# A graph network kernel: parts of a product taken into earlier stretches, rings of four for stores, the opening reordered

**Profile.** One profiled execution on the slowest core, in us unless ns is written; L12 is line 12 of the kernel. 1 busy time (PEld: TensorE's weight loads), 2 busy tenths in 40 slices (PEclk: granted clock), 3 DMA queues, 4 the chain that ended last, 5 costly groups with the idle time before them and its releaser, 6 DMA issues. The chain is left out here.

```text
span 7484.1 us, 107155 instructions
## 1 busy us (share of the span) xinstructions
PE 5228.1 (70%) x20515; PEld 2968.0 (40%) x20515; DVE 4244.8 (57%) x11933; ACT 2038.3 (27%) x4740; POOL 4607.0 (62%) x4338
## 2 busy tenths in 40 slices
PE   0265555555648888877765999677399977747997
PEld 0143343434435555544442444344144433323333
DVE  1244444444435555545556666344666659988998
ACT  0122222222223333323321222344122224421111
POOL 0377777777756666657752555777155567733555
PEclk9688888888879999988887999898699989978999
DMA  7444444444436666649972445677144559944554
GB/s 313 60 102 100 98 95 100 99 99 100 96 105 187 181 178 175 177 135 294 299 240 85 151 158 161 203 249 248 64 146 155 160 182 297 298 140 127 155 162 135
DMA packets 829284, 1217.86 MB, mean 163 GB/s; under 512 B 179424, under 2 KB 381126, under 8 KB 826847
## 3 DMA queue, kind: packets, MB, share of 16 engines
q1 hardware_dynamic: 520197, 734.30, 31.5%
q0 software_dynamic: 181984, 248.06, 15.8%
q10 hardware_dynamic: 127008, 234.48, 8.5%
HBM read 703.84 MB, written 560.34 MB: 169 GB/s over the span
## 5 line engine op out<-in xcount | busy, mean ns | idle before, releaser
L1718 POOL DMA_INDIRECT src_rows_g<-x_rows,gidx_g x1176 | 1230.6, 1046 | 389.2 <-issue 338.9
L2202 POOL DMA_INDIRECT x_rows<-rows_n,sidx_n x784 | 797.5, 1017 | 869.3 <-ACT node_scores L2277 527.6
L2233 PE MATMUL p_sum_n<-scaled_n,gat_f 128*128 128x512 f32 x2352 | 1085.8, 605 | 0.0
L757 POOL DMA_INDIRECT sums_out<-rev_rows,ridx x392 | 642.5, 1639 | 228.0 <-issue 149.7
L2316 DVE TENSOR_TENSOR scaled_n<-difference_n,p_wide_n 128x512 f32<-128x512 f32 x1176 | 726.8, 679 | 38.2 <-DMA difference_n<-differences 26.8
L2233 PEld LDWEIGHTS p_sum_n<-scaled_n,gat_f 128*128 128x128 f32 x2352 | 459.3, 195 | 586.9 <-issue 579.1
L2202 POOL DMA_INDIRECT out<-normal_n,sidx_n x392 | 385.4, 983 | 464.2 <-DVE normal_n L1173 367.8
L1408 POOL DMA_INDIRECT slot_rows<-new_rows,places x392 | 396.2, 1011 | 249.5 <-DVE places L1564 115.7
L2218 PE MATMUL p_wide_n<-pieces_n,sel 12*128 12x512 bf16 x1176 | 391.9, 386 | 220.4 <-DMA pieces_n<-pieces_table 133.2
L2267 ACT ACTIVATE new_t_n<-sums_t_n,bias_cols 128x512 f32<-128x512 f32 x294 | 212.1, 722 | 1222.7 <-DVE sums_t_n L2337 1222.7
L958 DVE TENSOR_TENSOR hidden<-hid,b_edge 128x256 f32<-128x256 f32 x392 | 166.5, 425 | 662.0 <-PE hid L850 662.0
(11 more groups left out here) (323 smaller groups left out, 10473.6 us busy)
## 6 DMA issues: line engine op xcount, KB each, us to landing
alone_in_g<-x_first_t SPq DMA_DIRECT2D x294, 256.0 KB
differences<-difference_g ACTq DMA_DIRECT2D x294, 256.0 KB
difference_n<-differences SPq DMA_DIRECT2D x294, 256.0 KB
ends_t_n<-nodes_t SPq DMA_DIRECT2D x294, 256.0 KB, 3.3
x_rows<-alone_rows_g ACTq DMA_DIRECT2D x196, 272.0 KB
hidden_before_t<-hid_cols SPq DMA_DIRECT2D x98, 512.0 KB, 3.7
hidden_before<-hidden_before_t SPq DMA_DIRECT2D x98, 512.0 KB, 3.9
nodes_t<-ends_next_n ACTq DMA_DIRECT2D x196, 256.0 KB
```

The lines of the kernel that those rows point to most:

```text
L757: pool.indirect_dma_start(sums_out[:, :], bass.IndirectOffsetOnAxis(ap=ridx[:, half, k:k + 1], axis=0), rev_rows[:, half, k, :], None, com ...
L1718: pool.indirect_dma_start(rows[:, slot, c, :], None, x_rows[:, :], bass.IndirectOffsetOnAxis(ap=gidx[:, slot, c:c + 1], axis=0)).then_inc( ...
L2202: pool.indirect_dma_start(table[:, :], bass.IndirectOffsetOnAxis(ap=sidx[:, slot, c:c + 1], axis=0), normal[:, slot, c, :] if last else ro ...
L2233: mm = nc.tensor.matmul(p_sum[place][:, :], s.gat_f[:, layer, h * D:(h + 1) * D], scaled[:, place, h, :], start=False, stop=h == HEADS - 1)
```

**Old kernel.**

| what, of the kernel before | us |
|---|---|
| span of the profiled execution | 7484.1 |
| first window with the work of gathering, layers 0, 1, 2 (from) | about 3345, 4725, 6100 |
| weighing, layers 0, 1, 2 (from, until) | 4000 to 4710, 5395 to 6095, 6775 to 7460 |
| weighing layer 0, 4050 to 4650: PE busy by 75 us windows | 71.3 to 73.4 |
| the same: product of differences L2316, mean of one, four a block | 0.679 |
| the same: scan L2337, mean of one, one a block | 1.272 |
| the same: bias and relu L2267 on ScalarE, one a block | 0.721 |
| the same: masking L2308, one a block | 0.691 |
| the same, busy in 600 us and 86 blocks: L2316, L2337, L2308 | 212.6, 109.4, 59.4 |
| gathering layer 0, 3375 to 3825: DMA share, POOL busy in 75 us | 0.90 to 0.97, 57.6 to 58.5 |
| gathering layer 2, 6150 to 6600: DVE, POOL busy in 75 us | 69.0 to 70.3, 57.9 to 58.2 |

**Reference program.**

```python
# message pass: hidden layer over both ends of an edge, both directions, summed at the nodes
agg = _propagate(node_states, from_idx, to_idx, msg_W1, ...) + _propagate(node_states, to_idx, from_idx, rev_W1, ...)
h = relu(concat([agg, node_states]) @ upd_W1 + upd_b1)
x = layernorm(x + node_states + h @ upd_W2 + upd_b2)
# three layers, src and dst with self loops
for i in range(3):
    h = (x @ W[i]).reshape(n, 4, -1)
    e = leaky_relu((h * a_src).sum(-1)[src] + (h * a_dst).sum(-1)[dst], 0.2)
    ex = exp(e - segment_max(e, dst)[dst])
    alpha = ex / segment_sum(ex, dst)[dst]
    y = segment_sum(alpha[:, :, None] * h[src], dst).mean(axis=1) + b[i]
    x = y + y @ skip_W[i] + skip_b[i]          # relu except in the last layer
out = layernorm(x_before + x)
```

**Change tried.**

- The opening issues the loads of edges and weights first. The clearing of tables goes from SyncE's queue to ScalarE's and waits for the weights; the table `slot_rows` is no longer cleared, it is now the first part of `sums_in`. Neighbouring keys across partitions come from two small products with shift matrices instead of trips through HBM.
- In layers 0 and 1 the own part (`minus_w` times the ends) is multiplied in the gathering stretch, copied by ScalarE and stored (256 KB a block). Layer 0 stored the ends before, layer 1 stored nothing of the kind. The weighing stretch loads it and VectorE adds it (`joined`) ahead of the scan; TensorE has four products a block there, not five. In layer 0's gathering, `p_node` has one bank and not two.
- In the weighing stretches `rows`, `ends_next`, `sidx` and `normal` have rings of four.
- In layer 2 the final scaling of four 128x128 tiles a block goes from VectorE to ScalarE (`centre`), after one small new operation on VectorE (`spread_of`), in the gathering and in the weighing stretch.

```diff
-def zero_tables(nc, first, late):
+def zero_tables(nc, s, tables):
...
-            @block.sync
-            def _(sp):
-                sp.wait_ge(q.cleared, 1)
-                for sem, tables in ((stored, first), (late_stored, late)):
...
+            @block.scalar
+            def _(act):
+                nonlocal count
+                act.wait_ge(q.cleared, 1)
+                act.wait_ge(s.weights_loaded, 16 * s.weight_loads)
...
+def between_partitions(nc, pe, s, shifted, edge_cols):
+    nc.tensor.matmul(shifted[:, 0:1], s.down[:, :], edge_cols[:, 0:1], start=True, stop=True)
+    return nc.tensor.matmul(shifted[:, 1:2], s.up[:, :], edge_cols[:, 1:2], start=True, stop=True)
...
+def spread_of(nc, q, dve, moments, rstd, shift, n, place):
+    v = nc.vector
+    dve.wait_ge(q.rstd_ready, n + 1)
+    v.reciprocal(rstd[:, place, :], rstd[:, place, :]).then_inc(q.inverted, 1)
+    dve.wait_ge(q.inverted, n + 1)
+    if begun(n - 2):
+        dve.wait_ge(q.normed, 4 * (n - 1))
+    v.scalar_tensor_tensor(shift[:, place, :], moments[:, place, :, 0], -1.0, rstd[:, place, :], ALU.mult, ALU.mult
+                           ).then_inc(q.shifted, 1)
...
+def centre(nc, q, act, rows, to, rstd, shift, n, place):
+    act.wait_ge(q.shifted, n + 1)
+    for c in range(4):
+        nc.scalar.activation(to[:, c, 0:D], rows[:, c, :], ACT.Identity, bias=shift[:, place, c:c + 1],
+                             scale=rstd[:, place, c:c + 1]).then_inc(q.normed, 1)
...
(gathering, PE)
+                    if not last and live(j):
+                        if first:
+                            pe.wait_ge(q.masked, j + 1)
...
+                        nc.tensor.matmul(p_own[:, :], s.minus_w[:, layer, :], ends_t[:, slot % 2 if first else slot, :],
+                                         start=True, stop=True).then_inc(q.own_ready, 1)
...
(gathering, ACT)
-                        if first:
-                            act.dma_start(block_rows(nodes_t, block_at(n)), ends_t[:, place, :]
+                        if not last:
+                            act.wait_ge(q.own_kept, n + 1)
+                            act.dma_start(block_rows(own_parts, block_at(n)), own_part[:, place, :]
...
+                        nc.scalar.copy(own_part[:, slot % 2, :], p_own[:, :]).then_inc(q.own_kept, 1)
...
(weighing)
-        ends_next = sb("ends_next", [P, 2, BLOCK])
-        rows = sb("rows", [P, 2, 4, RW])
-        sidx = sb("sidx", [P, 2, 4], I32)
+        ends_next = sb("ends_next", [P, RING, BLOCK])
+        rows = sb("rows", [P, RING, 4, RW])
+        sidx = sb("sidx", [P, RING, 4], I32)
...
-                        if begun(n - 2):
-                            dve.wait_ge(stored[place], 32 * (n - place))
-                            dve.wait_ge(ends_stored[place], 8 * (n - place))
+                        if begun(n - RING):
+                            landed(dve, stored, n - RING, place, 4)
+                            landed(dve, ends_stored, n - RING, place, 1)
...
-                        normalise(nc, q, dve, total[:, place], normal[:, place], moments, rstd, n, place)
+                        spread_of(nc, q, dve, moments, rstd, shift, n, place)
...
+                        if not last:
+                            landed(dve, nodes_loaded, n, (ring - 1) % RING, 1)
+                            if begun(n - 2):
+                                dve.wait_ge(q.scanned, n - 1)
+                            v.tensor_tensor(joined[:, place, :], ends_t[:, (ring - 1) % RING, :], p_sum[place][:, :], ALU.add
+                                            ).then_inc(q.joined, 1)
+                            dve.wait_ge(q.joined, n + 1)
...
(build)
-    slot_rows = dram("slot_rows", (SLOTS, RW))
+    slot_rows = sums_in[0:SLOTS, :]
...
-        make_constants(nc, s)
...
-            sums_zeroed = later.enter_context(zero_tables(nc, (sums_out, sums_in[SLOTS:ROWS, :]), (slot_rows,)))
-            load_weights(nc, s, w)
...
+                load_edges(nc, s, src, dst)
+                combine = opening.enter_context(load_weights(nc, s, w))
+                make_constants(nc, s)
+                sums_zeroed = opening.enter_context(zero_tables(nc, s, (sums_out, sums_in[SLOTS:ROWS, :])))
...
+                plan_segments(nc, s, slot_plan, goes_table)
+                combine()
+                sums_zeroed()
```

More of the change, by code:

```diff
@@ L109, in _ @@
             nc.gpsimd.memset(s.sel_f[:, :, :], 1.0).then_inc(q.filled, 1)
-            pool.wait_ge(q.filled, 10)
+            nc.gpsimd.memset(s.down[:, :], 0.0).then_inc(q.filled, 1)
+            nc.gpsimd.memset(s.up[:, :], 0.0).then_inc(q.filled, 1)
+            pool.wait_ge(q.filled, 12)
+            for shift, base in ((s.down, 1), (s.up, -1)):
+                nc.gpsimd.affine_select(out=shift[:, :], in_=shift[:, :], compare_op=ALU.not_equal, fill=1.0,
+                                        base=base, pattern=[[-1, P]], channel_multiplier=1)
             nc.gpsimd.affine_select(out=s.ident[:, :], in_=s.ident[:, :], compare_op=ALU.not_equal, fill=1.0,
@@ L158, in _ @@
                 nc.vector.memset(zeros[:, :], 0.0).then_inc(q.cleared, 1)
-            @block.sync
-            def _(sp):
-                sp.wait_ge(q.cleared, 1)
-                for sem, tables in ((stored, first), (late_stored, late)):
[L164 to L170, removed]
+            @block.scalar
[3 more added lines that the diff above has]
+                act.wait_ge(s.weights_loaded, 16 * s.weight_loads)
+                for table in tables:
+                    rows = table.rearrange("(p r) w -> p (r w)", p=P)
+                    width = rows.shape[1]
+                    for c in range(0, width, part * W):
+                        n_cols = min(part * W, width - c)
+                        act.dma_start(rows[:, c:c + n_cols], zeros[:, 0:n_cols]).then_inc(stored, 16)
+                        count = count + 1
         def first_done():
             with phase(nc, "zeroed") as (block, q):
-                @block.sync
-                def _(sp):
-                    sp.wait_ge(stored, 16 * counts[stored])
+                @block.scalar
+                def _(act):
+                    act.wait_ge(stored, 16 * count)
         yield first_done
[L179 to L183, removed]
+    nc.clear_and_free_semaphores([stored])
     nc.all_engine_barrier()
+def between_partitions(nc, pe, s, shifted, edge_cols):
+    nc.tensor.matmul(shifted[:, 0:1], s.down[:, :], edge_cols[:, 0:1], start=True, stop=True)
+    return nc.tensor.matmul(shifted[:, 1:2], s.up[:, :], edge_cols[:, 1:2], start=True, stop=True)
 def load_edges(nc, s, src, dst):
@@ L360, in _, with reload_pairs @@
                 pool.wait_ge(stored[half], ITERS * 64)
-def reload_pairs(nc, s, table):
-    with phase(nc, "reload", "loaded") as (block, q):
+def reload_pairs(nc, s, name, table):
+    with phase(nc, f"reload_{name}", "loaded") as (block, q):
         @block.sync
@@ L376, in sb @@
             return ctx.enter_context(nc.sbuf_tensor(name, shape, dt))
-        before = sb("order_before", [P, T, 2], I32)
         key = sb("order_key", [P, T])
-        key_before = sb("order_key_before", [P, T])
+        rise = sb("order_rise", [P, T])
+        edge_cols = sb("order_edge_cols", [P, 2])
         least = sb("order_least", [P, 1])
         least_row = sb("order_least_row", [1, 2])
+        shifted = ctx.enter_context(nc.psum_tensor("order_shifted", [P, 512], F32))
         row = ctx.enter_context(nc.psum_tensor("order_row", [P, 512], F32))
[L384 to L393, removed]
+        with phase(nc, "order", "step", "cols_ready", "shifted", "least_ready", "turned") as (block, q):
             @block.vector
@@ L438, in sb @@
             return ctx.enter_context(nc.sbuf_tensor(name, shape, dt))
-        before = sb("before", [P, T, 2], I32)
-        after = sb("after", [P, T, 2], I32)
         key = sb("key", [P, T], F32)
-        key_before = sb("key_before", [P, T], F32)
-        key_after = sb("key_after", [P, T], F32)
+        edge_cols = sb("edge_cols", [P, 2], F32)
+        beside = sb("beside", [P, 2], F32)
         first = sb("first", [P, T], F32)
@@ L461, in _ @@
             def _(sp):
[L462 to L471, removed]
                 sp.wait_ge(q.linear, 4)
@@ L489, in _ @@
                 dve.wait_ge(q.numbered, 2)
-                v.memset(before[:, :, :], -1).then_inc(q.padded, 1)
-                v.memset(after[:, :, :], -1).then_inc(q.padded, 1)
-                dve.wait_ge(q.loaded, 80)
                 steps = Steps(dve, q.step)
                 steps.then(v.tensor_copy(key[:, :], s.pairs[:, :, 0]))
-                steps.then(v.tensor_copy(key_before[:, :], before[:, :, 0]))
-                steps.then(v.tensor_copy(key_after[:, :], after[:, :, 0]))
+                steps.wait()
+                v.tensor_scalar(edge_cols[:, 0:1], key[:, T - 1:T], 1.0, None, ALU.add).then_inc(q.cols_ready, 1)
```

(104 more changed lines are left out.)

115 lines of the change are left out of this document (61 added, 54 removed).

**Predicted.** It took TensorE, then VectorE, to bound weighing 0 and 1, TensorE weighing 2 after the change, and GpSimd's issuing gathering. 7487 - 140 (opening) - 133 (weighing 0, 1) - 36 (weighing 2) + 14 (gathering) = 7192 us, range 7110 to 7290.

**After the run.** New time over old: 0.9495, so faster.

The kernel after takes 7104.12 us (median of 4 runs, 7087.28 to 7116.5) against 7481.07 us for the kernel before (4 runs, 7473.26 to 7487.08). The ratio is 0.9495, with a 95% interval of 0.9472 to 0.9518. The profiled execution of the kernel after took 7116.5 us, with a span of 7114.8 us.

A forecast was written before the change was run, and what follows sets the result against it.

The forecast's parts named there:

- sum for VectorE's pace: Weighing, layers 0 and 1: VectorE becomes the limit at 6.3 us a block instead of 6.98, saving 133 us.
- The term for weighing 2: Weighing, layer 2: scaling leaves VectorE, TensorE then binds at about 6.55 us a block against 6.92, saving 36 us.
- The opening, 140 us less: Program start: only one table's clearing stays beside planning, first gather at about 130 us instead of 276, saving 140 us.
- TensorE as the limit of weighing 0 and 1 before the change, busy 96%: Weighing, layers 0 and 1, before: TensorE busy 96% at 6.98 us a block; one product less brings it to some 5.9.
- Gathering, 14 us more: Three gathering stretches: GpSimd's issuing paces them at 5.36 us a block; the new product fits closely, 14 us lost.
- Message pass and update, no change forecast: Message pass and update: a difference of 0 us was forecast.

**Why the prediction missed its range.**

The step that failed is the sum for VectorE's pace in the weighing stretches of layers 0 and 1 after the change: 6.3 us a block were forecast, its list takes 5.78 us from start to start. That made the term 80 us too small. The term for weighing 2 was 38 us too small; 27 us more lost in gathering and 22 us in the message pass than forecast hid part of both, and a total only 6 us below the range is in so far luck.

Of the 369 us between the two profiled executions 213 come from weighing 0 and 1, 146 from the opening and 74 from weighing 2; the rest of the program gave some 64 back. The main cause of the gain in weighing 0 and 1 is that the rings of four opened a round that two-deep stores had closed; only then did the product taken off TensorE bring anything. The timeline of the kernel before shows one turn of it, within weighing 0 (start us, us, engine, line, with what released it):

```profile
4212.35 0.17 DVE L2306 COPY sidx_n<-slot_plan_sb 128x4 int32 x1 [2.25 <-DMA x_rows<-rows_n,sidx_n]
...
4215.51 1.27 DVE L2337 TENSOR_TENSOR_SCAN sums_t_n<-goes_n,sums_t_n,p_sum_n 128x512 f32<-128x512 bf16 x1
...
4216.95 0.72 ACT L2267 ACTIVATE new_t_n<-sums_t_n,bias_cols 128x512 f32<-128x512 f32 x1 [5.37 <-DVE sums_t_n L2337]
...
4218.18 0.21 ACT L2277 COPY node_scores<-p_rows_n 128x16 f32 x1
...
4219.29 1.20 POOL L2202 DMA_INDIRECT x_rows<-rows_n,sidx_n  x1 [1.97 <-DVE sidx_n L2306]
...
4223.38 0.98 POOL L2202 DMA_INDIRECT x_rows<-rows_n,sidx_n  x1 [0.31 <-issue]
...
4226.28 0.28 DVE L2306 COPY sidx_n<-slot_plan_sb 128x4 int32 x1 [3.07 <-DMA x_rows<-rows_n,sidx_n]
```

VectorE is let go at 4212.35, masks, scales four tiles and ends a scan at 4216.78. ScalarE adds the bias to that block and, behind it in its list, copies the rows of the block before, until 4218.39. GpSimd starts four scatters from 4219.29 to 4224.36. (Its row names VectorE's `sidx_n`, the copy of 4218.87, since that ended last; but that copy is for the next block. The copy that these scatters need was made at 4212.35, and they start 0.90 us behind ScalarE's, as the scatters of 4205.16 do behind the copies that end at 4204.26.) They land, and at 4226.28 VectorE may begin the block two further on. That is 13.93 us for two blocks, 6.97 a block, and the kernel ran at 6.98. TensorE isn't on that path. Waiting three blocks back makes the same round, with the join's 0.7 us, 14.6 us over three blocks or 4.9 us each, less than VectorE needs for its own list, and the wait should no longer bind. The measured times bear this out. With the product moved but the stores awaited two back, the two stretches took 754.2 and 756.5 us: the join lengthens the round by 0.7 us in two blocks, 0.35 times 98 is 34 us, and 37 to 38 were measured. Awaited three back they took 611.2 and 613.6 us. The estimate of 4.9 us leaves something out: VectorE still waited 19.0 us of 300 for the scatter there, so the landings came later than it says, though not late enough to lengthen a block.

From the last scatter's end to VectorE's release pass 1.9 us. The Trainium skill, DMA: Bandwidth & Descriptors, section Anatomy of one DMA — SWDGE (gpsimd) path, puts most of a transfer's fixed cost of about 2 us into the confirmation of the last write; the trace agrees in size, and it doesn't show the parts.

In the kernel after, the list of VectorE is what closes, as the timeline shows for one block:

```profile
4198.73 0.69 DVE L2373 SCALAR_TENSOR_TENSOR ends_next_n<-goes_n,new_t_n 128x512 f32<-128x512 bf16 x1 [0.73 <-ACT new_t_n L2332]
4199.33 2.47 DVE L2381 TENSOR_TENSOR scaled_n<-difference_n,p_wide_n 128x512 f32<-128x512 f32 x4
4201.73 0.68 DVE L2401 TENSOR_TENSOR joined_n<-ends_t_n,p_sum_n 128x512 f32<-128x512 f32 x1
4202.44 1.28 DVE L2409 TENSOR_TENSOR_SCAN sums_t_n<-goes_n,sums_t_n,joined_n 128x512 f32<-128x512 bf16 x1
4203.64 0.14 DVE L2371 COPY sidx_n<-slot_plan_sb 128x4 int32 x1
...
4203.76 0.72 ACT L2332 ACTIVATE new_t_n<-sums_t_n,bias_cols 128x512 f32<-128x512 f32 x1 [4.34 <-DVE sums_t_n L2409]
...
4204.51 0.69 DVE L2373 SCALAR_TENSOR_TENSOR ends_next_n<-goes_n,new_t_n 128x512 f32<-128x512 bf16 x1 [0.73 <-ACT new_t_n L2332]
```

From start to start: masking 0.60, four scalings 2.40, join 0.71, scan 1.20, and 0.87 until the bias is there, 5.78 us together. Each operation starts 0.07 to 0.09 us before the one ahead of it has ended, except behind the join, on which the scan waits. The Trainium skill, Perfetto Trace Analysis, section Optimizing Scalar/DVE Operations, says that the write-acknowledgement part of a VectorE instruction overlaps with the next one; the trace agrees, with 2.40 us from start to start for 2.47 us shown.

GpSimd is a rival for this limit: it waits for nobody either, and between 4050 and 4425 its scatters and their issue gaps fill 376.7 us of 375. The trace speaks against it. VectorE waits for no scatter, and its operations are shown as long as in the kernel before (scaling 680 ns for 679, masking 692 for 691), so GpSimd holds it up nowhere. Nor does GpSimd fall behind, as an engine that sets the pace would until the four buffers are full: between ScalarE's last copy of a block and its first scatter lie 1.16 to 1.17 us in 28 blocks on end and 2.44 to 2.45 us in the next 66. For the second kind:

```profile
4204.99 0.21 ACT L2342 COPY node_scores<-p_rows_n 128x16 f32 x1
...
4207.65 0.98 POOL L2260 DMA_INDIRECT x_rows<-rows_n,sidx_n  x1 [0.30 <-issue]
```

Its single scatters vary instead, from 0.98 to 1.36 us within a block, 1148 ns in the mean where 1017 were shown before; why is not shown. No run made VectorE's list shorter, so how much a shorter one would bring before GpSimd is the limit stays open.

Point by point:

- **The opening, 140 us less.** It became 146.3 us shorter. The clearing of 27 MB stands from 52 to about 120 us and the first gather at 129.8 us, where 130 was forecast. Right in size, and the clearing ends ahead of the gather as forecast; no run separates what each of the three changes to the opening brings.
- **TensorE as the limit of weighing 0 and 1 before the change, busy 96%.** Wrong. With one product a block fewer and nothing else changed the kernel before kept 716.2 and 710.5 us there. Its busy share was no measure of its work: 236 matmuls were shown for 71.92 us there, and with the rings of four alone 262 of the same fill 75.00 us, at 6.34 us a block.
- **VectorE as the limit after it, at 6.3 us a block.** The engine was right by the timeline above, and TensorE is ruled out: without a head's product the stretches stayed at 609.2 and 611.9 us. The size was not: this is the step that failed. The forecast summed shown durations, put 0.95 us for the bias and 0.2 us for semaphores, 6.3 together. Measured were 5.78 from start to start. From first to last scatter the pace of a stretch went from 6.90 to 5.82 us a block (676.0 and 570.1 us for 98), 1.08 us less where 0.68 was forecast; 0.40 us in 2 times 98 blocks is 78 us, which is what this term (133 forecast, 212.9 measured) fell short by.
- **What brings that gain.** The forecast let the product and the rings add up without asking which does what. Measured for a stretch of about 718 us: rings alone about 55 us less, product alone 37 us more, both 106 us less. The product alone costs through the join that takes its place: leaving out a product without a join changed the kernel before by at most 9 us. First the round had to open; then TensorE with five products was next, at 6.34 us a block; then VectorE, at 5.78.
- **Weighing 2, 36 us less.** VectorE's scaling was its limit, as forecast; with it back the stretch took 705.4 us, without it 630.2. The term was mis-sized at half of the 74.1 us measured: it took TensorE, with its five products, to need 6.55 us a block. After the change the stretch took 6.07 us a block (594.7 us from first to last scatter, 98 blocks) with the same five products. TensorE is then busy 74.3 of 75 us and VectorE 71.3, and neither waits more than 6 us of 300 (6600 to 6900); which of them is the limit now was not tested.
- **Gathering, 14 us more.** It was 41.3 us more in the profiled run. Of this, moving the scaling to ScalarE cost gathering 2 some 14 us: five runs with it there took 558.4 to 567.6 us, three with it on VectorE 548.0 to 551.9. The forecast had none of that. VectorE waited 53.7 us of 450 for the stores of differences to land there, against 1.3 us before, and ScalarE, which starts those stores, 118.4 us for the new operation ahead of the scaling. The waits of VectorE and of ScalarE in gathering 2 of the kernel after, 5850 to 6300 (us in total, times, longest), show both:

```profile
DVE difference_g L1951 <- DMA differences<-difference_g: 53.7, 54, 2.2
...
ACT normal_g L1639 <- DVE shift_g L1631: 118.4, 81, 3.6
```

  That the late starts of these stores are the link was argued from the order of ScalarE's list, not tested. In gathering 1, five runs with the own parts took 538.0 to 558.9 us, three without 536.3 to 537.6. VectorE waited 128.7 us of 200 (4800 to 5000) for the stores of differences there, in the kernel before 78.4 us of 300 (4900 to 5200); how much of the loss that makes stays open.
- **Message pass and update, no change forecast.** Six runs with the change took 3087.5 to 3112.5 us, two without it 3090.6 and 3079.4. What of the 21.9 us is the change's stays open.

The sum of the table is -370.1 us, against -369.3 between the spans. The forecast's terms sum to -295, so 75 of the 88 us between 7192 and 7104 lie in these points; the rest lies between the profiled executions and the medians.

**What to carry to other kernels.**

Where an engine waits for a store to land, walk the whole round, through every engine's list in order back to the same wait, and divide by the number of blocks over which it closes: if that is the measured time a block, the depth of the ring is the limit, and one more buffer can be worth more than any work removed. A busy share of 96% doesn't prove an engine the limit; leaving out a piece of its work tests it, and a time that stays rules it out. Forecast an engine's closed list from start to start in a trace, not from shown durations plus allowances, and remember that work moved to an idle engine delays whatever that engine starts behind it.

**What the runs showed that was not expected.**

Removing one product of TensorE's alone made a stretch slower, by 37 us of 718, since the join that took its place stood on the round through the scatter. TensorE was shown busy for 72.3 of 75 us in the kernel before, yet a product less brought 0.1 and 9.2 us in two stretches of about 718, and the same products fit into 6.34 us a block where they had taken 6.90. And the depth acts as a step: 754 us with stores awaited two blocks back, 611 and 614 with three, 611.5 with four. After the change GpSimd, too, ran without a wait, at the pace that VectorE's list sets: its scatters grew longer instead of leaving it idle.
